# Adjacency counts of a graph kernel: table words loaded by turns, and zeros and row numbers sent in parts

### What does this kernel compute?

```python
neigh = x[col]
agg = jax.ops.segment_sum(neigh, row, num_segments=n)
```

### Which lines change?

Table words: the loop over turns now begins, on DVE, PE and ACT, with one load of the turn's four words, into four registers, with the same range check; the windows take their word from there. ACT, which works one window ahead, loads the words of the second window of the turn to the first of the next one, one word ahead of its loop, and three behind it.

Zeros and row numbers: SP sends two tiles of the zeros of `ACC` behind each of the first ten fills and the other six tiles behind the tenth, and two tiles of row numbers behind each of the next ten fills and the other six behind the twentieth. The five turns without a fill have no such transfer.

```diff
--- before.py
+++ after.py
@@ -762,7 +762,7 @@
 
 
     nc, a, C = k["nc"], k["a"], k["C"]
-    TURN = 4
+    TURN, ENG = 4, mybir.EngineType
     with ExitStack() as s:
         def sb(name, shape, dt=F32):
             return s.enter_context(nc.sbuf_tensor("adj_" + name, shape, dt))
@@ -787,6 +787,7 @@
         FILLS = 2 * TURNS // 5
         assert slots[0].shape[1] % FILLS == 0
         PART = slots[0].shape[1] // FILLS
+        places = a["places"].rearrange("p (n c) -> p n c", c=P)
         block = s.enter_context(nc.Block())
 
         MADE_AT = (0, 2, 3)
@@ -794,20 +795,24 @@
         def by_scalar(b):
             return b % TURN < TURN - 1
 
-        def over_windows(eng, step_of):
-            with eng.Fori(0, NW // TURN) as i:
-                for b in range(TURN):
-                    step_of(TURN * i + b, b, i)
-
-        def chunks_of(eng, w, earlier):
-
-            packed = eng.value_load(k["WTAB"][0:1, at(w)], min_val=0, max_val=128 * VPACK - 1)
-            f = nc.s_assert_within(packed & (WPACK - 1), 0, PHASE + ET, skip_runtime_bounds_check_because=WITHIN)
-            m = nc.s_assert_within((packed >> (WPACK.bit_length() - 1)) & 127, 1, 127,
+        def words_of(kind, w, count):
+            return nc.values_load_multi_w_load_instructions(k["WTAB"][0:1, at(w, count)], engines=[kind], min_val=0,
+                                                            max_val=128 * VPACK - 1)[1]
+
+        def chunks_of(word, earlier):
+
+            f = nc.s_assert_within(word & (WPACK - 1), 0, PHASE + ET, skip_runtime_bounds_check_because=WITHIN)
+            m = nc.s_assert_within((word >> (WPACK.bit_length() - 1)) & 127, 1, 127,
                                    skip_runtime_bounds_check_because=WITHIN)
-            further = nc.s_assert_within(packed >> (VPACK.bit_length() - 1), 0, 127,
+            further = nc.s_assert_within(word >> (VPACK.bit_length() - 1), 0, 127,
                                          skip_runtime_bounds_check_because=WITHIN)
             return f, m, further + earlier
+
+        def over_windows(eng, kind, step_of):
+            with eng.Fori(0, TURNS) as i:
+                words = words_of(kind, TURN * i, TURN)
+                for b in range(TURN):
+                    step_of(words[b], TURN * i + b, b, i)
 
         @block.sync
         def _(sp):
@@ -815,23 +820,35 @@
                 sp.wait_ge(evicted, w + 3)
                 sp.dma_start(a["adj"][at(w)].rearrange("o q d s -> (o q d) s"), out[b][:]).then_inc(stored[b], 16)
 
-            for s_ in range(2):
-                with sp.Fori(FILLS * s_, FILLS * (s_ + 1)) as i:
-                    for b in range(TURN):
-                        window(TURN * i + b, b, i)
-                    sp.dma_start(slots[s_][:, at(PART * i - PART * FILLS * s_, PART), :],
-                                 k["R"][:, 0:PART, :]).then_inc(zeros_out, 16)
-            zeros, sums = (t[:].rearrange("p n c -> p (n c)") for t in (k["R"], k["ACC"]))
-            over = sums.shape[1] - zeros.shape[1]
-            sp.dma_start(sums[:, over:], zeros).then_inc(zeros_out, 16)
-            sp.dma_start(sums[:, 0:over], zeros[:, 0:over]).then_inc(zeros_out, 16)
-            sp.dma_start(k["WHERE"][:].rearrange("p n c -> p (n c)"), a["places"]).then_inc(zeros_out, 16)
+            def zero_sums(rows, count):
+                sp.dma_start(k["ACC"][:, rows, :].rearrange("p n c -> p (n c)"),
+                             zeros[:, 0:count * VWC]).then_inc(zeros_out, 16)
+
+            def fill(slots_, i):
+                sp.dma_start(slots_[:, at(PART * i, PART), :], k["R"][:, 0:PART, :]).then_inc(zeros_out, 16)
+
+            zeros = k["R"][:].rearrange("p n d -> p (n d)")
+            SPREAD = (NT + 1) // FILLS
+            DONE = SPREAD * FILLS
+            with sp.Fori(0, FILLS) as i:
+                for b in range(TURN):
+                    window(TURN * i + b, b, i)
+                fill(slots[0], i)
+                zero_sums(at(SPREAD * i, SPREAD), SPREAD)
+            zero_sums(slice(DONE, NT + 1), NT + 1 - DONE)
+            with sp.Fori(FILLS, 2 * FILLS) as i:
+                for b in range(TURN):
+                    window(TURN * i + b, b, i)
+                fill(slots[1], i - FILLS)
+                sp.dma_start(k["WHERE"][:, at(SPREAD * i - DONE, SPREAD), :],
+                             places[:, at(SPREAD * i - DONE, SPREAD), :]).then_inc(zeros_out, 16)
+            sp.dma_start(k["WHERE"][:, DONE:, :], places[:, DONE:, :]).then_inc(zeros_out, 16)
             with sp.Fori(2 * FILLS, TURNS) as i:
                 for b in range(TURN):
                     window(TURN * i + b, b, i)
             for b in range(TURN):
                 sp.wait_ge(stored[b], 16 * TURNS + 16)
-            sp.wait_ge(zeros_out, 16 * (2 * FILLS + 3))
+            sp.wait_ge(zeros_out, 16 * (4 * FILLS + 2))
 
         @block.vector
         def _(dve):
@@ -841,9 +858,9 @@
             wide = [P, CHUNK, P]
             low = C[:, C_IOTA:C_IOTA + P].unsqueeze(1).to_broadcast(wide)
 
-            def window(w, b, i):
+            def window(word, w, b, i):
                 p = b % 2
-                f, m, v0 = chunks_of(dve, w, TURN // 2 * i + b // 2)
+                f, m, v0 = chunks_of(word, TURN // 2 * i + b // 2)
                 with dve.Fori(0, m) as j:
                     t = nc.s_assert_within(f + CHUNK * j, 0, PHASE + ETP, skip_runtime_bounds_check_because=WITHIN)
                     dve.wait_ge(used[p], v0 + j + 1)
@@ -857,7 +874,7 @@
                     if not by_scalar(b):
                         ins.then_inc(last_made[p], 1)
 
-            over_windows(dve, window)
+            over_windows(dve, ENG.DVE, window)
 
             dve.wait_ge(root_ready, 1)
             link(dve.scalar_tensor_tensor(out=bound[:, 2:3], in0=bound[:, 0:1], scalar=1.001 / math.sqrt(HD),
@@ -880,9 +897,9 @@
 
         @block.tensor
         def _(pe):
-            def window(w, b, i):
+            def window(word, w, b, i):
                 p = b % 2
-                _, m, v0 = chunks_of(pe, w, TURN // 2 * i + b // 2)
+                _, m, v0 = chunks_of(word, TURN // 2 * i + b // 2)
 
                 def add_nothing(first):
                     for c in range(2):
@@ -903,7 +920,7 @@
                     mm.then_inc(used[p], 1)
                 add_nothing(False).then_inc(summed, 1)
 
-            over_windows(pe, window)
+            over_windows(pe, ENG.PE, window)
 
         @block.scalar
         def _(act):
@@ -911,9 +928,9 @@
             for b in range(TURN):
                 act.sem_inc(stored[b], 16)
 
-            def last_onehot(w, b, i):
+            def last_onehot(word, b, i):
                 p = b % 2
-                f, m, v0 = chunks_of(act, w, TURN // 2 * i + b // 2)
+                f, m, v0 = chunks_of(word, TURN // 2 * i + b // 2)
                 if not by_scalar(b):
                     with act.Fori(0, m) as j:
                         act.sem_inc(far_ready[p], 1)
@@ -935,14 +952,16 @@
 
             act.wait_ge(all_ready, 1)
             act.activation(bound[:, 0:2], mostall[:, 0:2], ACT.Sqrt).then_inc(root_ready, 1)
-            last_onehot(0, 0, 0)
-            with act.Fori(0, NW // TURN - 1) as i:
+            last_onehot(words_of(ENG.Activation, 0, 1)[0], 0, 0)
+            with act.Fori(0, TURNS - 1) as i:
+                words = words_of(ENG.Activation, TURN * i + 1, TURN)
                 for b in range(TURN):
-                    last_onehot(TURN * i + b + 1, (b + 1) % TURN, i + (b + 1) // TURN)
+                    last_onehot(words[b], (b + 1) % TURN, i + (b + 1) // TURN)
                     evict(TURN * i + b, b, i)
+            words = words_of(ENG.Activation, NW - TURN + 1, TURN - 1)
             for w in range(NW - TURN, NW):
                 if w + 1 < NW:
-                    last_onehot(w + 1, (w + 1) % TURN, (w + 1) // TURN)
+                    last_onehot(words[w - NW + TURN], (w + 1) % TURN, (w + 1) // TURN)
                 evict(w, w % TURN, w // TURN)
```

### What does the profiler show before the change?

The page is one execution under the profiler, slowest core; times in us unless marked ns, Lnnn a source line. Parts: engine busy times, 40 slices in busy tenths (PEclk is TensorE's granted clock), DMA queues, the critical chain, the costliest instruction groups (busy, mean ns, idle before and its releaser), DMA issues. The chain is left out here.

```text
span 2377.0 us, 46115 instructions
## 1 busy us (share of the span) xinstructions
PE 2022.4 (85%) x10757; PEld 1611.7 (68%) x10758; DVE 1399.4 (59%) x3191; ACT 1199.6 (50%) x2508; POOL 848.9 (36%) x859
## 2 busy tenths in 40 slices
PE   7777865888888888869996495799999889999995
PEld 4444433666666666548885385799899877888885
DVE  8688876899999999883445435457425364111111
ACT  2488865777777777622323343455455433222221
POOL 3200000777777777511000667350131303031233
PEclk9899998999999999989995698899999989999998
DMA  4234451777777777510000675434334445565664
GB/s 158 82 151 169 167 191 71 204 206 207 206 208 208 206 206 207 158 47 1 3 1 1 228 219 170 120 107 124 100 104 121 154 158 184 196 219 200 218 225 150
DMA packets 154791, 359.75 MB, mean 151 GB/s; under 512 B 23634, under 2 KB 107415, under 8 KB 150615
## 3 DMA queue, kind: packets, MB, share of 16 engines
q1 hardware_dynamic: 98664, 202.78, 25.6%
q0 software_dynamic: 45520, 145.80, 21.7%
q10 hardware_dynamic: 10528, 10.23, 1.3%
HBM read 276.75 MB, written 78.00 MB: 149 GB/s over the span
## 5 line engine op out<-in xcount | busy, mean ns | idle before, releaser
L1024 POOL DMA_INDIRECT kv_pair<-kv,gather_idx x448 | 440.7, 984 | 147.7 <-issue 131.0
L3401 PE MATMUL ge_p<-ge_y_high,ge_counts_wide 128*128 128x256 f32 (+1 forms) x1250 | 325.1, 298 | 3.7 <-ACT ge_counts_wide L2692 1.7
L1133 PE MATMUL p_edge_q<-QX_kept,onehot_turned 128*128 x904 | 263.0, 414 | 72.1 <-ACT onehot_turned L1096 68.4
L3401 PE MATMUL ge_p<-ge_y_low,ge_counts_wide 128*128 128x256 f32 (+1 forms) x1250 | 309.3, 286 | 0.0
L1133 PEld LDWEIGHTS p_edge_q<-QX_kept,onehot_turned 128*128 128x128 f32 x904 | 154.6, 191 | 178.1 <-issue 163.0
L3401 PEld LDWEIGHTS ge_p<-ge_y_high,ge_counts_wide 128*128 128x128 f32 x1250 | 243.1, 194 | 7.8 <-DVE R_kept L2897 2.4
L3401 PEld LDWEIGHTS ge_p<-ge_y_low,ge_counts_wide 128*128 128x128 f32 x1250 | 243.6, 195 | 1.3
L1141 PE MATMUL p_sums<-R_kept 128*128 128x265 f32 x896 | 237.6, 387 | 0.3 <-DVE R_kept L1034 0.3
L901 PE MATMUL adj_p<-adj_onehot_src,adj_onehot_key 128*128 128x416 f16 x1030 | 204.1, 345 | 30.7 <-issue 15.7
L3527 PE MATMUL ge_p<-ge_y,ge_pack 128*128 128x256 f32 x928 | 213.0, 389 | 8.3 <-ACT ge_column_sums L2790 4.6
L2692 ACT CAST ge_counts_wide<-ge_counts 128x1664 fp32r<-128x1664 uint16 (+1 forms) x100 | 152.6, 1527 | 125.5 <-PE ge_p L3401 125.5
(11 more groups left out here) (615 smaller groups left out, 3791.7 us busy)
## 6 DMA issues: line engine op xcount, KB each, us to landing
ge_pack<-experts SPq DMA_DIRECT2D x29, 2052.0 KB, 8.7
ge_counts<-adj SPq DMA_DIRECT2D x400, 104.0 KB, 2.3
adj<-adj_counts SPq DMA_DIRECT2D x100, 208.0 KB, 1.9
slots_in<-R_kept SPq DMA_DIRECT2D x10, 896.0 KB, 3.6
slots_out<-R_kept SPq DMA_DIRECT2D x10, 896.0 KB, 3.6
experts_rows<-slots_in SPq DMA_DIRECT2D x30, 256.0 KB
ge_column_sums<-slots_in SPq DMA_DIRECT2D x30, 256.0 KB, 6.7
slots_out<-experts_y ACTq DMA_DIRECT2D x29, 256.0 KB, 2.6
```

The source lines that it names most:

```text
L1024: pool.indirect_dma_start(kv[r][:, j, :], None, a["kv"], bass.IndirectOffsetOnAxis(ap=idx[r][:, j:j + 1], axis=0)).then_inc(kv_in[r], 16)
L1133: mm = pe.matmul(pQ[q][:, j, 0:QW], oht[q][:, j, :], QX[:, at(w), :].squeeze(1), start=True, stop=True)
L3401: mm = pe.matmul(bank[:, off:off + D], wide[parity][:, j * P:(j + 1) * P], part[:, at(m), :].squeeze(1), start=opening and off == 0 and pa ...
```

### How fast was the old version?

| | |
|---|---|
| median of 3 runs | 2374.04 us (2373.87 to 2379.93) |
| the profiled execution: its own time | 2378.78 us |
| its span, first to last instruction | 2377.0 us |
| mean granted TensorE clock | 0.945 |
| busy: PE, DVE, ACT, POOL | 85%, 59%, 50%, 36% of the span |
| stage `adjacency` | about 99 to 398 us of the span |

### Faster or slower?

Run time went down by 0.6%.

The changed kernel took 2361.93 us (median of 6 runs, 2359.67 to 2364.85) where the kernel before took 2376.07 (6 runs beside it): a ratio of 0.994, interval 0.9925 to 0.9955. Timed again, with 12 and 23 runs, it was 2363.68 to 2370.79, ratio 0.9967 (0.9955 to 0.9979). The span of the first profiled execution fell from 2377.0 to 2358.7 us. Both comparisons lie on the forecast side, the first at the forecast size, the second at half of it. The two intervals meet only at 0.9955, so the profile has to show how much of either the change itself has made.

The account below looks back on a forecast made before the run. DVE and ACT were near their limit, with instruction queues late at table-word loads and one lump of transfers. Fill turns -5.5, lump -11.6, last turns +1.2, traffic +2: -13.9 us, forecast 2360 us (faster), range 2343 to 2379.

Parts of the forecast that it names:

- One of the signs of being wrong: Adjacency loop: four-word load over 0.9 us, slow DVE top load every turn, evictions awaiting stores, or last turns over 11 us.
- The lump: Zeros and row numbers issued together after the last fill: sending them in parts shortens two turns from 32.4 to 20.8, -11.6 us.
- The added traffic: Parts behind fills may slow table loads starting just behind: 0.1 us in each of 20 turns, 2 us; bound 12 us.
- The turn: One pass of four windows in the adjacency loop: 10.4 us with a fill or without; 10.69 before with a fill.
- I take 0.3, since the call makes one instruction and the row of one is nearest to it: Four-word load at the turn's top: costs 0.3 us like one word, bounds 0.3 to 1.2 us.
- ACT's sum: ACT's turn alone: 9.3 us of squares and evictions, about 10.2 us with its remaining gap at the top.
- The checks: Three more range checks at the turn's top: taken as 0.75 us on ACT, 0.9 us on DVE for load and checks' growth.
- ACT's three gaps become one of about 1 us after the turn's fourth eviction: Sign of being right: gaps of 0.55 and 0.37 us close; the 0.60 grows by 0.75 and shrinks by about 0.5.
- The first: Rival, loop's table loads: each further word costs about half a load, 0.15 us; turn 10.9, time 2371 us; chance 0.23.
- The second's price: Rival, turn's top: each further word costs a whole load, 0.31 us; 0.93 more per turn, 2382 us; chance 0.15.
- The third: Rival, turn's top: checks merged or hidden, a turn of 9.65 us, 18 us less, 2342 us; chance 0.17.
- The page of the Trainium skill: Objection on the four-word load: about 200 ns a register even in bulk, 0.6 us more a turn, 2374 to 2375 us.

Follow-up runs that it names:

- third experiment: The changed kernel with a shifted table copy so ACT's four words begin at a multiple of 16 bytes; ratio 0.9909 to the kernel before, stage 283.1 us.
- fifth experiment: The changed kernel with ACT's words at a multiple of 16 bytes, DVE's and PE's 4 bytes behind one; one execution of 2393.73 us, stage 312.7 us.
- fourth experiment: The changed kernel with each word's range check moved from the turn's top to the window using it; ratio 0.9897 to the kernel before, stage 278.6 us.

### Why was the prediction right, and where it was not?

The forecast of 2360 us met the 2361.93 measured first, within its range and on its side. Its mechanism was right in one half only, and part of the agreement is chance: the stage gave 5.9 us where 13.9 were forecast. One of the signs of being wrong came, a load of four words of over 0.9 us.

- *The lump.* Forecast -11.6 us; evictions 79 to 87 took 21.55 instead of 32.43 us, -10.9. Right, and with it what carried it: the parts cost the stores nothing, and ACT waits for none.
- *The added traffic.* Forecast 2 us; nothing in the changed kernel (217.95 us over the 19 turns, 217.97 without the parts), 0.4 to 1.8 with a load for every window. DVE's load at the turn's top was not caught, but for the one of 0.968 us, behind the 795 KB: there fill and remainder reach to 3.6 + 3.2 = 6.8 us by the prediction's own figures, past the load at 5.5. The sum had only the small parts in view.
- *The turn.* Forecast 10.4 us; 10.72 measured, with fill or without. From eviction 3 to 79 the loop took 217.95 us (118.30 to 336.25) where it took 214.47: +3.5 instead of -5.5. The last three turns took 31.49 instead of 29.35 us: +2.1 instead of +1.2. Of the 3.5 us, 3.2 are in the three turns with a second chunk, which the forecast took like the others; the sixteen others together are as long as before. Why those three lose more is open. The step that failed is **"I take 0.3, since the call makes one instruction and the row of one is nearest to it"**. It holds for DVE (0.344 us) and is wrong for ACT (0.911) and PE (0.609), and ACT's queue is the one that sets the turn. Third and fifth experiment show that on ACT the address of the four words makes the difference, 0.6 us. PE's four words begin at a multiple of 16 bytes; its loads of 0.6 us start while a count store is on its way, and the one that doesn't takes 0.329; that the store slows them is read from this alone. With ACT's load at 0.31 us, as the sum took it, the turn is 10.2 us (10.4 forecast) and the stage 16.9 us shorter than before (13.9 forecast); that the rest of ACT's sum comes out is in part two misses that cancel (below).
- *The checks.* Forecast 0.75 us on ACT for three, unhidden; they take 0.22 us each, and moving them shortened the turn by 0.59 us (fourth experiment). Right.
- *Where the gap goes.* "ACT's three gaps become one of about 1 us after the turn's fourth eviction": there, but of 1.91 us: the 0.60 of before, 0.66 of checks and 0.63 of load make 1.89. So the 0.5 us by which it was to shrink, as PE's queue has no load there, did not come. That cancels against another miss: an eviction delays ACT by 0.73 us (213.99 to 214.72), not 0.9, three times a turn. DVE's gap is 0.69 us.
- *The rivals.* The first (the loop pays for dearer words, the lump's gain stays, 2371 us) describes the stage best, which gave 5.9 us where that rival leaves some 3 of 13.9: three further words cost ACT 0.63 us more than one. The second's price, 0.31 us a word, was not reached. The third fell: the checks are neither merged nor hidden.
- *The page of the Trainium skill*, Runtime: NRT & Kernel Launch, "Instruction fetch mechanics". By its 0.2 us a register, four words on ACT come to 0.28 + 0.6 = 0.88 us, an estimate; the traces have 0.911, and 0.967 for DVE 4 bytes behind a multiple of 16, so they agree there, from SBUF. Where four words begin at a multiple of 16 bytes the traces differ: ACT's and DVE's take 0.03 us more than one word.

So the stage gave 10.9 - 3.5 - 2.1 and 0.6 ahead of eviction 3, 5.9 us, not 13.9, and the first comparison most likely added what other stages happened to give. What stays open is why those stages take a longer or a shorter form in an execution.

### What carries over to other kernels?

Here four words for an engine's registers came in one load for nearly the price of one (0.31 us on ACT, 0.34 on DVE) where they began at a multiple of 16 bytes from the table's start, but for 0.97 us behind 795 KB of zeros on DVE. Read the load's own row on each queue, since the same call took 0.34 us on one engine and 0.91 on another. Collecting loads and checks at the top of a loop took them out of places where they were hidden and laid them on the path in one piece; leaving each check where its value is used gave 0.59 us a turn. And hold a gain against the stage that was changed, in two profiles, before it is put down to the change.

### What did the runs show that was not expected?

Four words at a multiple of 16 bytes take 0.31 us on ACT and 0.34 on DVE; four that begin 4 bytes behind one take 0.91 and 0.97, which is 0.2 us for each further word. Three words are dear at either address, by one load of each kind:

```profile
L799 ACTq TENSOR_LOAD <-WTAB_kept x1: 707/707/707, 379.4 to 379.4; - x1
```

This is ACT's load at the end of the changed kernel; in the third experiment, where it begins at a multiple of 16 bytes, the same load takes:

```profile
L801 ACTq TENSOR_LOAD <-WTAB_ACT_kept x1: 711/711/711, 368.4 to 368.4; - x1
```
